# First tile's gate and up products split into high and low steps, a one-source threshold step, and a reordered start

## What was changed

For tile 0, gate and up now run through first_gate and first_up. They take all blocks of high x by high w and of low x by high w first, and only then, behind a wait of its own, high x by low w; in first_gate the low-weight product of step c - 1 follows the high-weight products of step c. The new value of the threshold comes from tensor_scalar with two per-row operands in place of scalar_tensor_tensor. The buffer of the seldom used exact search is narrower. The order of steps is changed on VectorE, ScalarE, TensorE and GpSimd throughout; the order of the DMA issues on SyncE is not touched.

```diff
             def move_threshold(n, k):
...
-                V.scalar_tensor_tensor(thr_new[:, :], signed[:, :], step[:, k:k + 1], thr[:, :], ALU.mult, ALU.add)
+                V.tensor_scalar(thr_new[:, :], signed[:, :], step[:, k:k + 1], thr[:, :], ALU.mult, ALU.add)
...
VectorE, tiles 0 and 1
+            xT_low(0)
             gate_low(0)
-            xT_low(0)
             gate_low(1)
             gate_low(2)
             gate_low(3)
+            up_low(0)
             stats_in(1)
-            up_low(0)
+            up_low(1)
             x_hat(1)
-            up_low(1)
             start_threshold(0)
             stats_in(2)
             up_low(2)
             move_threshold(0, 0)
+            x_hat(2)
             xT_low(1)
             move_threshold(0, 1)
-            x_hat(2)
+            stats_in(3)
+            move_threshold(0, 2)
+            down_low(0)
             up_low(3)
-            move_threshold(0, 2)
+            move_threshold(0, 3)
+            down_low(1)
             scale_lin(0)
-            down_low(0)
-            move_threshold(0, 3)
-            stats_in(3)
-            down_low(1)
             move_threshold(0, 4)
             make_product(0)
             move_threshold(0, 5)
             largest_below(0)
...
TensorE
+            def rows_by_block(dst, lhs, w, c, first=False, last=False):
+                for c0, cn in BANKS:
+                    mm = nc.tensor.matmul(dst[:, c0:c0 + cn], lhs[:, c * P:(c + 1) * P], w[:, c, c0:c0 + cn],
+                                          start=first, stop=last)
+                return mm
+
+            def first_gate(c):
+                hi, lo = xT_bufs(0)
+                if c == 0:
+                    pe.wait_ge(xT_hi_ready, 1)
+                pe.wait_ge(gate_hi_ready, c + 1)
+                rows_by_block(ps_gate, hi, gate_hi, c, first=c == 0)
+                if c == 0:
+                    pe.wait_ge(xT_lo_ready, 1)
+                rows_by_block(ps_gate, lo, gate_hi, c)
+                if c > 0:
+                    pe.wait_ge(gate_lo_ready, c)
+                    rows_by_block(ps_gate, hi, gate_lo, c - 1)
+                if c == KC - 1:
+                    pe.wait_ge(gate_lo_ready, KC)
+                    rows_by_block(ps_gate, hi, gate_lo, c, last=True).then_inc(gate_done, 1)
+
+            def first_up(c):
+                hi, lo = xT_bufs(0)
+                pe.wait_ge(up_hi_ready, c + 1)
+                rows_by_block(ps_up, hi, up_hi, c, first=c == 0)
+                rows_by_block(ps_up, lo, up_hi, c)
+                pe.wait_ge(up_lo_ready, c + 1)
+                last = rows_by_block(ps_up, hi, up_lo, c, last=c == KC - 1)
+                if c == KC - 1:
+                    last.then_inc(up_done, 1)
...
-            gate(0, 0)
-            gate(0, 1)
-            gate(0, 2)
-            gate(0, 3)
-            up(0, 0)
+            first_gate(0)
+            first_gate(1)
+            first_gate(2)
+            first_gate(3)
+            first_up(0)
+            first_up(1)
             xT(1)
-            up(0, 1)
-            up(0, 2)
+            first_up(2)
             pe.wait_ge(silu_ready, 1)
             gate(1, 0)
             gate(1, 1)
             gate(1, 2)
-            up(0, 3)
+            first_up(3)
             gate(1, 3)
+            xT(2)
             pe.wait_ge(product_ready, 1)
             up(1, 0)
-            xT(2)
             up(1, 1)
...
```

More of the change, by code:

```diff
@@ L468, in _ @@
             count(0, 1)
+            down_high(0)
+            count(0, 2)
             up_high(3)
-            count(0, 2)
-            down_high(0)
             count(0, 3)
@@ L474, in _ @@
             count(0, 4)
+            count(0, 5)
+            xT_high(2)
+            count(0, 6)
+            silu(1)
+            magnitude(1)
             down_high(2)
-            count(0, 5)
+            count(1, 0)
             down_high(3)
+            count(1, 1)
+            lin_high(0)
+            count(1, 2)
             down_high(4)
[L479 to L483, removed]
+            count(1, 3)
             down_high(5)
-            count(1, 1)
+            count(1, 4)
             down_high(6)
-            count(1, 2)
+            count(1, 5)
+            silu(2)
             down_high(7)
[L489 to L492, removed]
+            magnitude(2)
+            down_high(8)
             mT_high(0, 0)
-            magnitude(2)
-            mT_high(0, 1)
-            down_high(8)
             xT_high(3)
             count(1, 6)
+            lin_high(1)
+            count(2, 0)
+            mT_high(0, 1)
             mT_high(0, 2)
+            count(2, 1)
             down_high(9)
-            count(2, 0)
+            count(2, 2)
             down_high(10)
-            count(2, 1)
-            lin_high(0)
-            count(2, 2)
             count(2, 3)
@@ L508, in _ @@
             count(2, 5)
+            count(2, 6)
             silu(3)
+            lin_high(2)
+            mT_high(1, 0)
             magnitude(3)
-            count(2, 6)
-            mT_high(1, 0)
+            mT_high(1, 1)
+            count(3, 0)
+            mT_high(1, 2)
+            count(3, 1)
             x2T_high(0)
[L514 to L519, removed]
+            xT_high(4)
             count(3, 2)
-            xT_high(4)
-            lin_high(3)
             count(3, 3)
@@ L527, in _ @@
             count(3, 6)
+            lin_high(3)
+            mT_high(2, 0)
+            mT_high(2, 1)
             magnitude(4)
-            mT_high(2, 0)
             count(4, 0)
-            mT_high(2, 1)
             count(4, 1)
+            xT_high(5)
+            count(4, 2)
             mT_high(2, 2)
-            count(4, 2)
-            xT_high(5)
             count(4, 3)
@@ L538, in _ @@
             count(4, 5)
+            count(4, 6)
             silu(5)
-            count(4, 6)
             magnitude(5)
+            mT_high(3, 0)
+            x2T_high(1)
+            mT_high(3, 1)
             count(5, 0)
-            x2T_high(1)
-            mT_high(3, 0)
             count(5, 1)
+            mT_high(3, 2)
             xT_high(6)
             count(5, 2)
-            mT_high(3, 1)
             count(5, 3)
-            mT_high(3, 2)
             count(5, 4)
+            x2T_high(2)
             count(5, 5)
@@ L556, in _ @@
             mT_high(4, 0)
-            x2T_high(2)
+            count(6, 0)
             mT_high(4, 1)
-            count(6, 0)
+            count(6, 1)
             mT_high(4, 2)
-            count(6, 1)
             count(6, 2)
@@ L573, in _ @@
                 mT_high(i - 2, 0)
+                count(i, 0)
+                count(i, 1)
+                x2T_high(i - 3)
                 mT_high(i - 2, 1)
-                count(i, 0)
+                count(i, 2)
                 mT_high(i - 2, 2)
-                count(i, 1)
-                count(i, 2)
                 xT_high(i + 1)
                 count(i, 3)
-                x2T_high(i - 3)
                 count(i, 4)
@@ L744, in exact_search @@
                 dve.drain()
-                for c0, cn in BANKS:
-                    equal, kept, number = scratch[:, c0:c0 + cn], mag[:, b, c0:c0 + cn], numbers[:, 0:cn]
+                for c0 in range(0, INNER, SCAN):
+                    equal, kept, number = scratch[:, c0:c0 + SCAN], mag[:, b, c0:c0 + SCAN], numbers[:, :]
                     V.tensor_tensor_scan(number, equal, equal, carry[:, :], ALU.add, ALU.max)
                     dve.drain()
-                    V.tensor_copy(carry[:, :], numbers[:, cn - 1:cn])
+                    V.tensor_copy(carry[:, :], numbers[:, SCAN - 1:SCAN])
                     V.tensor_tensor(equal, number, equal, ALU.mult)
@@ L863, in _ @@
             start_threshold(1)
+            xT_low(2)
             down_low(2)
-            xT_low(2)
-            down_low(3)
[L867 to L874, removed]
+            x_hat(3)
+            move_threshold(1, 0)
+            hand_over(0)
+            scale_lin(1)
+            move_threshold(1, 1)
@@ L875, in _ @@
+            make_product(1)
+            move_threshold(1, 2)
+            down_low(3)
+            scale_lin(2)
             move_threshold(1, 3)
-            down_low(5)
             keep(0)
             move_threshold(1, 4)
-            down_low(6)
-            down_low(7)
+            down_low(4)
+            scale_lin(3)
+            down_low(5)
             move_threshold(1, 5)
-            mT_low(0, 0)
             largest_below(1)
+            make_product(2)
             xT_low(3)
-            mT_low(0, 1)
@@ L886, in _ @@
             settle(1)
             start_threshold(2)
+            mT_low(0, 0)
+            down_low(6)
+            stats_in(4)
+            move_threshold(2, 0)
+            mT_low(0, 1)
+            down_low(7)
             mT_low(0, 2)
+            move_threshold(2, 1)
+            lin_low(0)
             down_low(8)
+            x_hat(4)
+            move_threshold(2, 2)
             down_low(9)
```

(222 more changed lines are left out.)

98 lines of the change are left out of this document (41 added, 57 removed).

## What the kernel has to compute

```python
def _L0_attn_ref(x, w_gate, w_up, w_down):
    s = silu(einsum('bsh,ih->bsi', x, w_gate))
    k = int(0.5 * I)
    _, idx = top_k(-abs(s), k)              # the k smallest magnitudes of each row
    s = s.at[rows, idx].set(0.0)
    s = s * einsum('bsh,ih->bsi', x, w_up)
    return einsum('bsi,hi->bsh', s, w_down)

def _L0_ffn_ref(x, weight, weight_scale):
    w = weight_dequant(weight, weight_scale)   # one factor per 128x128 block
    return einsum('bsi,oi->bso', x, w)

x = x + _layernorm(_L0_attn_ref(_layernorm(x), w_gate, w_up, w_down))
x = x + _layernorm(_L0_ffn_ref(_layernorm(x), weight, weight_scale))
```

## The kernel as it stood

| what | before |
|---|---|
| median of 3 runs | 464.22 us (464.14 to 465.21) |
| profiled execution | 464.41 us |
| its span | 462.6 us |
| TensorE busy | 445.5 us (96%) |
| VectorE busy | 357.2 us (77%) |
| ScalarE busy | 274.0 us (59%) |
| granted TensorE clock | 0.999 of full |

### Its profile

One profiled execution on the slowest core, in us unless ns is written; L12 is line 12 of the kernel. 1 busy time (PEld: TensorE's weight loads), 2 busy tenths in 40 slices (PEclk: granted clock), 3 DMA queues, 4 the chain that ended last, 5 costly groups with the idle time before them and its releaser, 6 DMA issues.

```text
span 462.6 us, 6732 instructions
## 1 busy us (share of the span) xinstructions
PE 445.5 (96%) x2220; PEld 375.1 (81%) x2220; DVE 357.2 (77%) x898; ACT 274.0 (59%) x378; POOL 70.2 (15%) x151
## 2 busy tenths in 40 slices
PE   6898989999999999999999999999999999999994
PEld 5777878888888888888888888888888888888783
DVE  6869689869786987777887777787767777688885
ACT  5879787757466663665546655564665646557200
POOL 1300001001112113201202020120202111020034
PEclk9999999999999999999999999999999999999999
DMA  8960000000010022010201002010110101011002
GB/s 334 406 221 23 3 23 2 0 25 0 2 68 2 1 68 70 23 47 0 70 0 47 23 10 60 2 68 2 39 32 0 45 2 45 2 45 47 1 13 79
DMA packets 10249, 22.58 MB, mean 49 GB/s; under 512 B 1152, under 2 KB 1152, under 8 KB 10208
## 3 DMA queue, kind: packets, MB, share of 16 engines
q1 hardware_dynamic: 10208, 22.10, 13.6%
HBM read 17.90 MB, written 4.19 MB: 48 GB/s over the span
## 4 chain that ended last, share of the span: by engine, by line
PE 86%; DVE 5%; SPq 3%; DMA 2%; issue 1%; POOL 1%; ACT 1%; DVEq 0%; POOLq 0%; ACTq 0%
PE ps_down L1107 8%; PE ps_down L1110 8%; PE ps_up L1107 8%; PE ps_down L1108 8%; PE ps_up L1108 8%; PE ps_up L1110 8%; PE ps_gate L1107 8%; PE ps_gate L1108 8%; PE ps_gate L1110 7%; PE ps_gate L1162 4%; PE ps_lin L1107 3%; DMA x_in<-x_dram 2%; PE ps_lin L1110 2%; PE ps_lin L1108 2%; SPq L285 2%; PE ps_lin L1115 1%
## 5 line engine op out<-in xcount | busy, mean ns | idle before, releaser
L436 ACT ACTIVATE signs<-mag,thr 128x1383 int8<-128x1383 f32 x112 | 162.4, 1450 | 84.9 <-DVE thr L689 80.6
L1107 PE MATMUL ps_up<-up_hi,xT_hi 128*128 128x512 f32 x180 | 68.1, 379 | 1.8 <-DVE up_lo L638 1.8
L1107 PE MATMUL ps_gate<-gate_hi,xT_hi 128*128 128x512 f32 x180 | 66.9, 372 | 2.0 <-DVE xT_lo L638 2.0
L1107 PE MATMUL ps_down<-down_hi,mT_hi 128*128 128x512 f32 (+1 forms) x165 | 67.0, 406 | 1.7 <-DVE xT_lo L638 1.6
L1108 PE MATMUL ps_up<-up_lo,xT_hi 128*128 128x512 f32 x180 | 66.4, 370 | 0.0
L1108 PE MATMUL ps_gate<-gate_lo,xT_hi 128*128 128x512 f32 x180 | 66.4, 370 | 0.0
L1110 PE MATMUL ps_down<-down_hi,mT_lo 128*128 128x512 f32 (+1 forms) x165 | 64.7, 392 | 0.0
L1108 PE MATMUL ps_down<-down_lo,mT_hi 128*128 128x512 f32 (+1 forms) x165 | 64.4, 390 | 0.0
L424 ACT ACTIVATE gated<-ps_gate,ln_in_rstd 128x1376 f32<-128x1376 f32 x16 | 22.6, 1410 | 56.7 <-PE ps_gate L1110 56.7
L1110 PE MATMUL ps_up<-up_hi,xT_lo 128*128 128x512 f32 x180 | 46.9, 369 | 0.0
L1110 PE MATMUL ps_gate<-gate_hi,xT_lo 128*128 128x512 f32 x180 | 46.8, 368 | 0.0
(11 more groups left out here) (170 smaller groups left out, 811.6 us busy)
## 6 DMA issues: line engine op xcount, KB each, us to landing
x_in<-x_dram SPq DMA_DIRECT2D x16, 256.0 KB, 2.7
x_res<-x_dram SPq DMA_DIRECT2D x14, 256.0 KB, 2.7
out_dram<-x_res SPq DMA_DIRECT2D x14, 256.0 KB, 2.0
weights_low<-w_gate_t_dram SPq DMA_DIRECT2D x4, 688.0 KB, 6.1
weights_low<-w_up_t_dram SPq DMA_DIRECT2D x4, 688.0 KB, 11.1
weights_low<-w_down_t_dram SPq DMA_DIRECT2D x5, 512.0 KB, 14.0
weights_low<-w_lin_t_dram SPq DMA_DIRECT2D x1, 1024.0 KB, 13.5
mag<-x_dram SPq DMA_DIRECT2D x2, 256.0 KB, 2.9
```

The costliest lines, as they stand in the source:

```text
L436: nc.scalar.activation(signs[:, :], mag[:, n % 2, 0:INNER + PADS], ACT.Sign, bias=thr[:, :], scale=-1.0, accum_out=signed[:, :]).then_inc( ...
L1107: nc.tensor.matmul(dst, lhs_hi, rhs_hi, start=first, stop=False)
```

## A guess before measuring

The prediction took TensorE to bound the kernel and summed 464.2 + 4.1 (late up(1, 0)) - 0.4 (transpose) - 0.2 (end) = 467.7 us, range 465.8 to 469.8, with a chance of 0.87 for slower.

## Measured

Change in run time: +1.7%.

| what | before | after |
|---|---|---|
| median | 464.62 us (464.14 to 465.21, 4 runs) | 472.6 us (471.29 to 473.85, 4 runs) |
| ratio | | 1.0166, interval 1.0141 to 1.019 |
| profiled execution | 464.41 us | 473.58 us |
| its span | 462.6 us | 471.8 us |
| TensorE busy | 445.5 us | 452.3 us |

The kernel is slower, as forecast, but by 8.0 us instead of 3.5, and outside the range of 465.8 to 469.8 us. The four executions fall in two pairs: 473.58 and 473.85 us at a mean clock of 0.987 and 0.986, and 471.62 and 471.29 us at 0.994 and 0.990.

A forecast was written before the change was run, and what follows sets the result against it.

The forecast's parts named there:

- whatever the start loses reaches the end in full: Whole kernel: TensorE is busy without a gap from 85 to 430 us, so any start gain or loss reaches the end.
- the load of tile 3 would hold VectorE for 7 us: VectorE's start: tile 3's statistics, moved behind the second threshold move, wait for x landing at 32.55 us, holding VectorE 7 us.
- tile 0's product near 38.7 us, ending near 40.4: VectorE behind the load: product starts near 38.7 us, ends near 40.4 against 36.25 before; up(1, 0) starts 4.1 us late.
- gives back 0.4: TensorE's start: the transpose moved ahead of up(1, 0) recovers 0.4 us of its 4.1 us delay.
- the end may give 0.2: End of the kernel: a possible gain of 0.2 us, subtracted in the sum.
- TensorE's last wait of the start, 1.59 us before: TensorE at 62.78 us: the 1.59 us wait should come back in about its size, now for tile 2's product.
- the one-source threshold step: VectorE's threshold moves: the new form of the step was claimed to be worth next to nothing.
- The split first tile: TensorE's start: gate starts about 2 us earlier, finishes some 1.5 us earlier; most of that is eaten before 25 us.

## Afterwards

### Why the prediction had the main cause right and the size too low

The main cause of the outcome: the statistics of tile 3 of x were moved ahead of the third threshold move in VectorE's list, where VectorE has nothing to do but wait 7.01 us for a load that lands at 32.6 us. TensorE then waits 5.03 us for a low part of up that VectorE makes behind it. With that one step put back in the changed kernel it took 466.7 us instead of 472.6; with that one step moved up in the kernel before, and nothing else, it took 470.8 us against 465.7.

The forecast was a loss of 3.5 us; the medians lost 8.0. The traced execution of the changed kernel is 9.2 us longer in its span (471.8 against 462.6), and this sum accounts for it: tile 0's product starts 4.9 us late (39.55 against 34.61), 1.0 us more passes from there to the end of TensorE's last wait of the start (0.75 of it behind the first fall of the clock, 0.25 with the new order), 1.6 us go to the clock behind that wait, 1.0 us to the new order from there to tile 7, and 0.7 us to the rest. Point by point:

- Right: that whatever the start loses reaches the end in full, as TensorE has no idle time later to give back. The delay was 8.5 us at tile 7 and 9.2 us at the end. With the one step moved up in the kernel before, it was 6.3 us at the product, 6.4 at tile 7 and 6.4 at the end.
- Right: that the load of tile 3 would hold VectorE for 7 us, as its landing time does not depend on who waits. Forecast 32.55 us, measured 32.63, though the load went out 1.0 us later. Nothing ran on VectorE in those 7.01 us, though up's last low part had its input from 28.5 us on. The Trainium skill, "PSUM — Partial Sum Buffer", section "Engine vs sequencer instructions", has the queues of ScalarE, VectorE and GpSimd as strict first in, first out; the trace agrees.
- Nearly right: tile 0's product near 38.7 us, ending near 40.4. It ran from 39.55 to 41.19, 0.85 us later than summed: a gap of 0.52 us in the first threshold move behind the load was not in the sum, and the two moves with the count between them took 2.9 us instead of 2.6.
- The first wrong step is a term that was not there: the clock. The changed kernel's long waits were priced as idle time alone. Behind the 5.03 us wait the granted clock was at one half until about 42.5 us, and behind the 1.86 us wait again, from 70 to 73.4 us. The first fall cost 0.75 us: from the product to TensorE's last wait of the start it took 29.16 us, and 28.41 with the wait before it filled with small matmuls, which kept the clock at 1.00. The second fall cost 1.6 us, as no wait behind it hides anything: with the waits before both filled the kernel took 471.0 us, with only the first filled 472.7. Behind the first wait, matmuls of 512 columns started 0.43 us apart; at full clock it was 0.23 us. The Trainium skill, "TensorE: Matmul & The Clock Gate", section "Part 1: The HAM clock gate", has the array's clock at 1.2 GHz after it has been idle and at 2.4 GHz when busy. By that a slow matmul takes twice the time of a fast one; the trace has 1.9 times.
- The second wrong step: that the transpose of tile 2, moved ahead of the product, "gives back 0.4". It gave nothing that shows. The sum followed TensorE there, but with TensorE's waits filled and the clock at 1.00 the stretch from the product to the last wait of the start took 28.4 us in three kernels, against 28.2 in the kernel before, and VectorE and ScalarE set its pace. So the whole delay of the product, 4.9 us, arrived at the end of that stretch, with 1.0 us on top, where the forecast had 3.7.
- The third wrong step: "the end may give 0.2". The new order cost 1.0 us between the start and tile 7 in every kernel that had it and kept the clock (126.2 against 125.2 us, three kernels against two), of which 0.5 us is a new wait of TensorE for a low part of the masked product at 128 us. It cost 0.7 us more behind tile 7: 0.25 us in the loop over tiles, where a tile takes 27.47 instead of 27.43 us, and 0.4 us ahead of the end of the last tile's gate. The 55.2 us behind that were as long as before, so the end gave nothing. What the other half of the 1.0 us is was not tried.
- Right: that TensorE's last wait of the start, 1.59 us before, comes back in about its size. It was 1.86 us.
- Small, as said, but not run alone: the one-source threshold step. It is slower, not faster: a whole threshold move takes 0.70 instead of 0.63 us. It may be part of the 0.25 us above, as threshold moves lie one behind the other in that stretch; no run shows it.
- The split first tile began gate 1.9 us sooner (6.96 against 8.83 us), as forecast, and nothing of it was left by tile 1's gate, which started at 24.68 against 24.46 us: TensorE had waited 1.20 us for the second high part of gate, whose weights came later in this execution, and 0.99 us for the low part of tile 1's x. With the statistics put back, in an execution without the first of these waits, it started at 23.51 us, and the 0.9 us were lost again in a wait of 2.96 us for tile 0's product. That this step came to nothing is read from the traces; the split was not run alone.

Without the early wait the rest of the change comes to 466.7 us against 465.7 us, ratio 1.0018 with an interval of 0.9999 to 1.0037: no gain, and by the medians no loss that can be told for sure. The traces and the lowest times have 2.1 to 2.3 us there. The reason is not settled: the kernel before scattered by 3.6 us in that comparison, and what differed between its executions was not traced. The two pairs of times of the changed kernel (473.7 and 471.5 us) may differ by whether the clock falls behind the 1.86 us wait. That fits in direction, as the fall cost 1.6 of these 2.3 us where it was measured, but only one execution was traced, so this is argued and not shown.

### What to carry to other kernels

In a listed order, look up when each load lands and set its first waiter no earlier than that: moving a 0.7 us step ahead of its data cost 5 to 7 us here, since it held a low part, a threshold chain and a count behind it. Before a gain or a fill on the bounding engine is counted, ask which engine sets the pace of that stretch: with the step put back, filling TensorE's 3 us wait gave nothing (466.9 against 466.7 us at best), and in the traced execution it only moved the fall of the clock to a place where it cost (468.5 us). Price a long wait of TensorE at its length and at what runs at half clock behind it, and count the second in full only where no later wait hides it: the fall with a wait behind it cost 0.75 us here, the one without 1.6.

### What the runs showed of the hardware that was not expected

- The length of a wait did not decide alone whether the clock fell behind it. It stayed at 1.00 behind 2.37 us in the kernel before and fell behind 1.86 us in the kernel after, which also had the 5.03 us wait; it fell behind 2.23, 2.30, 2.96, 4.43 and 6.95 us in others, and stayed behind 0.86, 1.24, 1.59 and 1.69 us.
- The threshold step with two per-row operands is slower than the form with a tensor as second source: 96 of each, median 265 against 209 ns.
- One VectorE pass over 128x1376 values took 2.76 us in the kernel after where it took 1.65 us before, seven times of seven from 200 to 400 us. It now starts within 20 ns of a residual addition of GpSimd, which ran beside none of the seven before, and a one-column step of GpSimd behind that takes 1.34 us. From the timeline of the kernel after:

```profile
271.84 2.76 DVE L694 SCALAR_TENSOR_TENSOR scratch<-mag,thr 128x1376 f32<-128x1376 f32 x1
```

```profile
271.86 1.30 POOL L345 TENSOR_TENSOR x_res<-x_res,normed 128x512 f32<-128x512 f32 x1
273.31 1.34 POOL L338 TENSOR_TENSOR ln_mid_var_eps<-ln_mid_mean_var,eps_col 128x1 f32<-128x1 f32 x1 [0.16 <-issue]
```

  The pass is 1.1 us longer, about the length of the addition. The Trainium skill, "SBUF — State Buffer", section "SBUF: two separate sides", has the two engines take turns on a shared pair of ports, each for a whole instruction, where VectorE's instruction has two inputs in SBUF. The lengths fit that, but no run took the overlap away. TensorE was busy for 219.97 us of the 220 from 200 to 420 us, so no wait of TensorE came of it.
